# A graph layer on 8 cores: the node layers of batch 6 moved behind the last edge product, and a shorter norm

## What was changed

Four things are changed.

- The first node product of batch 6 stands behind tile 10 of batch 7 instead of tile 6, and its relu moves with it. Its other two products stand behind the last edge product: layer 2, then layer 1 of batch 7, then the output of batch 6, then layers 2 and output of batch 7. ScalarE's order follows.
- The norm takes r, ScalarE's reciprocal root of 4(s/64 + eps), for the sum of squares s, and VectorE makes the result by one Newton step, r(3 - 4(s/64 + eps)r^2), in place of a root, a reciprocal, a Newton step on the root, and a second reciprocal. VectorE has four steps in place of five. The function that is called at the start on a dummy is changed with it.
- The last product of a group of two batches, the output by the factor of each node, is one operation on 128 columns in place of two on 64.
- The sum of squares and the root have two buffers in SBUF, by turns, where the root lay in PSUM before. So ScalarE's squares of a group wait for the norm of the group before the last, no longer for the last.

```diff
--- before.py
+++ after.py
@@ -38,8 +38,9 @@
 PACK_CHUNK, X_CHUNK, NAT_CHUNK = 9, (11, 21, 36), (16, 32, 48, 56, 60)
 ADD_EYE = 15
 PE_NODE = (6, 10, 13)
+PE_SIX, ACT_SIX = 10, 6
 ACT_BIAS, ACT_PREP, ACT_NODE, ACT_ROOT = (0, 6), (2, 1), (3, 5), 6
-DVE_NORM = (29, 30, 30, 31, 31)
+DVE_NORM = (29, 30, 31, 31)
 
 
 def build_gnn(nc, x_ones, adj_t, adj_rows, adj_n, adj_first, pack, edge_pack, node_pack, out_pack, out):
@@ -94,12 +95,13 @@
         node1 = sb("node1", [H, 2 * N])
         node2 = sb("node2", [H, 2 * N])
         squares = sb("squares", [N, 2, F])
-        total = sb("total", [N, 2])
+        total_of = sb("total", [N, 2, 2])
+        root_of = sb("root", [N, 2, 2])
         var4 = sb("var4", [N, 2])
-        inv2 = sb("inv2", [N, 2])
-        std = sb("std", [N, 2])
+        error = sb("error", [N, 2])
         rstd = sb("rstd", [N, 2])
-        quarter_eps = sb("quarter_eps", [N, 1])
+        four_eps = sb("four_eps", [N, 1])
+        less_eps = sb("less_eps", [N, 2])
         y_out = sb("y_out", [N, 2, 2, F])
         root_in = sb("root_in", [N, 1])
         ones = nc.const_aps.tensor(1.0, [H, 2 * N], BF16)
@@ -189,15 +191,17 @@
 
             return (act_bank if g == LAST else node_bank)[:, 0:2 * N]
 
+        def layer_done(g, layer):
+
+            order = [(h, k) for h in range(LAST) for k in range(3)]
+            order.insert(order.index((LAST - 1, 2)), (LAST, 0))
+            order += [(LAST, 1), (LAST, 2)]
+            return order.index((g, layer)) + 1
+
         def dev_ps(g):
             if g == LAST:
                 return z_of(ALL)[:, HALF, 0:2 * F]
             return node_bank[:, 2 * N:2 * N + 2 * F]
-
-        def std2(g):
-            if g == LAST:
-                return z_of(ALL)[:, HALF + 1, 0:2]
-            return node_bank[:, 2 * N + 2 * F:2 * N + 2 * F + 2]
 
         def freed(tile, half):
 
@@ -313,7 +317,7 @@
         @block.scalar
         def _(act):
             act.wait_ge(root_in_set, 1)
-            nc.scalar.activation(root_in[:], root_in[:], ACT.Sqrt)
+            nc.scalar.activation(root_in[:], root_in[:], ACT.Abs_reciprocal_sqrt)
 
             def first_y():
                 for j in ACT_FIRST:
@@ -373,23 +377,24 @@
             def node_relu(g, layer):
                 dst, bias = ((node1, b_n1), (node2, b_n2))[layer]
                 cols = len(GROUPS[g]) * N
-                act.wait_ge(node_mm, 3 * g + layer + 1)
+                act.wait_ge(node_mm, layer_done(g, layer))
                 nc.scalar.activation(dst[:, 0:cols], node_ps(g)[:, 0:cols], ACT.Relu, bias=bias
                                      ).then_inc(node_act, 1)
 
-            def root(g):
+            def roots(g):
                 size = len(GROUPS[g])
-                act.wait_ge(node_mm, 3 * g + 3)
-                if g:
-                    act.wait_ge(norm_step, NORM * g)
+                total, root = total_of[:, g % 2], root_of[:, g % 2]
+                act.wait_ge(node_mm, layer_done(g, 2))
+                if g >= 2:
+                    act.wait_ge(norm_step, NORM * (g - 1))
                 for k in range(size):
                     ins = nc.scalar.activation(squares[:, k, :], dev_ps(g)[:, k * F:(k + 1) * F], ACT.Square,
                                                accum_out=total[:, k:k + 1])
                 ins.then_inc(squared, 1)
                 act.wait_ge(squared, g + 1)
                 act.wait_ge(eps_set, 1)
-                nc.scalar.activation(std2(g)[:, 0:size], total[:, 0:size], ACT.Sqrt, bias=quarter_eps[:],
-                                     scale=0.25 / F).then_inc(root_done, 1)
+                nc.scalar.activation(root[:, 0:size], total[:, 0:size], ACT.Abs_reciprocal_sqrt,
+                                     bias=four_eps[:], scale=4.0 / F).then_inc(root_done, 1)
 
             act.wait_ge(vu_done, 1)
             nc.scalar.activation(first_vu[:].rearrange("p s n -> p (s n)"), first_ps, ACT.Copy
@@ -404,10 +409,12 @@
                         relu_y(n)
                     if b and p == 0:
                         save_firsts(b - 1)
-                    if b in ends and p in ACT_NODE:
+                    if b in ends and ends[b] < LAST - 1 and p in ACT_NODE:
                         node_relu(ends[b], ACT_NODE.index(p))
+                    if b == B - 1 and p == ACT_SIX:
+                        node_relu(LAST - 1, 0)
                     if b in ends and p == ACT_ROOT and ends[b] < LAST - 1:
-                        root(ends[b])
+                        roots(ends[b])
                     if (b, p) in ACT_VU:
                         save_vu(ACT_VU.index((b, p)))
                     if (b, p) == ACT_ROWS:
@@ -420,16 +427,18 @@
                         if tile == ALL - END:
                             save_firsts(B - 1)
                         sum_firsts(tile)
+            node_relu(LAST - 1, 1)
             node_relu(LAST, 0)
-            root(LAST - 1)
+            roots(LAST - 1)
             node_relu(LAST, 1)
-            root(LAST)
+            roots(LAST)
 
         @block.vector
         def _(dve):
             nc.vector.memset(zeros[:], 0.0).then_inc(zeros_set, 1)
             nc.vector.memset(root_in[:], 1.0).then_inc(root_in_set, 1)
-            nc.vector.memset(quarter_eps[:], 0.25 * LN_EPS).then_inc(eps_set, 1)
+            nc.vector.memset(less_eps[:], -4.0 * LN_EPS)
+            nc.vector.memset(four_eps[:], 4.0 * LN_EPS).then_inc(eps_set, 1)
 
             dve.wait_ge(early_done, 1)
             for j in DVE_FIRST:
@@ -475,30 +484,34 @@
 
             def norm(g, step):
                 size = len(GROUPS[g])
+                total, root = total_of[:, g % 2], root_of[:, g % 2]
                 if step == 0:
                     dve.wait_ge(squared, g + 1)
-                    for k in range(size):
-                        ins = nc.vector.tensor_scalar(var4[:, k:k + 1], total[:, k:k + 1], 0.25 / F, 0.25 * LN_EPS,
-                                                      ALU.mult, ALU.add)
+                    ins = nc.vector.scalar_tensor_tensor(out=var4[:, 0:size], in0=total[:, 0:size], scalar=-4.0 / F,
+                                                         in1=less_eps[:, 0:size], op0=ALU.mult, op1=ALU.add)
                 if step == 1:
                     dve.wait_ge(root_done, g + 1)
-                    ins = nc.vector.reciprocal(inv2[:, 0:size], std2(g)[:, 0:size])
+                    dve.wait_ge(norm_step, NORM * g + 1)
+                    for k in range(size):
+                        ins = nc.vector.scalar_tensor_tensor(
+                            out=error[:, k:k + 1], in0=var4[:, k:k + 1], scalar=root[:, k:k + 1],
+                            in1=root[:, k:k + 1], op0=ALU.mult, op1=ALU.mult)
                 if step == 2:
                     dve.wait_ge(norm_step, NORM * g + 2)
-                    for k in range(size):
-                        ins = nc.vector.scalar_tensor_tensor(
-                            out=std[:, k:k + 1], in0=var4[:, k:k + 1], scalar=inv2[:, k:k + 1],
-                            in1=std2(g)[:, k:k + 1], op0=ALU.mult, op1=ALU.add)
+                    ins = nc.vector.scalar_tensor_tensor(
+                        out=rstd[:, 0:size], in0=error[:, 0:size], scalar=3.0, in1=root[:, 0:size],
+                        op0=ALU.add, op1=ALU.mult)
                 if step == 3:
                     dve.wait_ge(norm_step, NORM * g + 3)
-                    ins = nc.vector.reciprocal(rstd[:, 0:size], std[:, 0:size])
-                if step == 4:
-                    dve.wait_ge(norm_step, NORM * g + 4)
                     if g >= 2:
                         dve.wait_ge(stored[g % 2], DMA * (g // 2))
-                    for k in range(size):
-                        ins = nc.vector.tensor_scalar(y_out[:, g % 2, k, :], dev_ps(g)[:, k * F:(k + 1) * F],
-                                                      rstd[:, k:k + 1], None, ALU.mult)
+                    if size > 1:
+                        ins = nc.vector.tensor_tensor(
+                            y_out[:, g % 2, 0:size, :], dev_ps(g)[:, 0:size * F].rearrange("p (k f) -> p k f", k=size),
+                            rstd[:, 0:size].unsqueeze(2).to_broadcast([N, size, F]), op=ALU.mult)
+                    else:
+                        ins = nc.vector.tensor_scalar(y_out[:, g % 2, 0, :], dev_ps(g)[:, 0:F], rstd[:, 0:1], None,
+                                                      ALU.mult)
                 ins.then_inc(norm_step, 1)
 
             for b in range(B):
@@ -630,10 +643,15 @@
                         vu_products(PE_VU.index(tile))
                     if tile == PE_ROWS:
                         bias_rows()
-                    if b in ends and t in PE_NODE:
+                    if b in ends and ends[b] < LAST - 1 and t in PE_NODE:
                         node_product(ends[b], PE_NODE.index(t))
-            for layer in range(3):
-                node_product(LAST, layer)
+                    if b == B - 1 and t == PE_SIX:
```

(6 more changed lines are left out.)

## The program it belongs to

```python
def layer(x, adj, W_e1, b_e1, W_e2, b_e2, W_n1, b_n1, W_n2, b_n2, W_out, b_out):
    innode = jnp.broadcast_to(x[:, None, :, :], (x.shape[0], n, n, x.shape[-1]))
    outnode = jnp.broadcast_to(x[:, :, None, :], (x.shape[0], n, n, x.shape[-1]))
    e_in = jnp.concatenate([innode, outnode], axis=-1)
    node2edge = jax.nn.relu(e_in @ W_e1 + b_e1)
    edge2edge = jax.nn.relu(node2edge @ W_e2 + b_e2)
    out = jnp.einsum('bij,bijh->bjh', adj, edge2edge)
    out = jax.nn.relu(out @ W_n1 + b_n1)
    out = jax.nn.relu(out @ W_n2 + b_n2)
    return jnp.concatenate([x, out], axis=-1) @ W_out + b_out

x = x + layer(x, adj, ...)
m, v = jnp.mean(x, axis=-1, keepdims=True), jnp.var(x, axis=-1, keepdims=True)
return (x - m) / jnp.sqrt(v + 1e-5)
```

## Baseline

| what | value |
| --- | --- |
| measured time, median of 3 (range) | 247.78 us (247.65 to 248.28) |
| time of the profiled execution | 247.68 us |
| its span, slowest of 8 cores | 245.9 us (244.3 to 245.9) |
| busy: TensorE, VectorE, ScalarE, GpSimd | 239.5, 235.5, 233.6, 223.9 us |
| mean granted TensorE clock | 0.990 to 0.993 of full speed |
| edge products (line 567) in the chain that ended last | 88% |
| busy in 229 to 236 us (7.00 us): TensorE, VectorE, ScalarE | 7.00, 6.53, 7.00 us |
| busy in 236 to 240 us (4.00 us): TensorE, VectorE, ScalarE | 2.94, 3.90, 3.28 us |
| start and duration of the last edge operation of VectorE (line 470) | 239.49 us, 0.35 us |
| ScalarE, node relu of batch 7, layer 1 (line 377), start and duration | 240.48 us, 0.37 us |
| ScalarE, squares of batch 6 (line 386) | 240.74 us |
| ScalarE, root of batch 6 (line 391), start and duration | 241.08 us, 0.27 us |
| ScalarE, node relu of batch 7, layer 2 (line 377), start | 241.42 us |
| ScalarE, squares of batch 7, start; product of batch 6 on VectorE (line 500), start and duration | 242.41 us; 242.03 us, 0.28 us |

### Profiler output for the unedited kernel

One profiled execution on the slowest core, in us unless ns is written; L12 is line 12 of the kernel. 1 busy time (PEld: TensorE's weight loads), 2 busy tenths in 40 slices (PEclk: granted clock), 3 DMA queues, 4 the chain that ended last, 5 costly groups with the idle time before them and its releaser, 6 DMA issues.

```text
span 245.9 us, 3895 instructions; the slowest of 8 cores (244.3 to 245.9 us)
## 1 busy us (share of the span) xinstructions
PE 239.5 (97%) x618; PEld 115.0 (47%) x618; DVE 235.5 (96%) x1318; ACT 233.6 (95%) x917; POOL 223.9 (91%) x77
## 2 busy tenths in 40 slices
PE   8999999999999999999999999999999999999982
PEld 7545444444444454544444445444444445444451
DVE  3999999999999989999999999999999999999993
ACT  3989999999999999999999999999999999999992
POOL 1999999999999999999999999999999999999200
PEclk9999999999999999999999999999999999999997
DMA  5999999999999999999999999989999999400000
GB/s 157 293 311 333 352 325 339 334 328 335 349 324 323 342 324 311 328 342 350 339 301 366 327 337 357 340 225 313 349 321 327 327 362 313 162 7 3 0 0 11
DMA packets 12763, 68.78 MB, mean 280 GB/s; under 512 B 2427, under 2 KB 3778, under 8 KB 5314
## 3 DMA queue, kind: packets, MB, share of 16 engines
q1 hardware_dynamic: 12738, 68.53, 84.4%
HBM read 68.26 MB, written 0.26 MB: 279 GB/s over the span
## 4 chain that ended last, share of the span: by engine, by line
PE 95%; DVE 2%; issue 1%; ACT 0%; ACTq 0%
PE z_ps L567 88%; PE z_ps L564 1%; PE node_bank L536 1%; PE z_ps L619 1%; DVE z_ps L470 1%; DVE prod L470 1%; PE node_bank L614 1%; PE node_bank L605 1%; PE node_bank L601 1%; PE node_bank L597 1%; PE node_bank L577 1%; PE node_bank L523 0%; ACT squares L386 0%; DVE y_out L500 0%; PE act_bank L601 0%
## 5 line engine op out<-in xcount | busy, mean ns | idle before, releaser
L567 PE MATMUL z_ps<-y_ring,edge_sb 128*128 128x512 f32 x506 | 221.1, 594 | 0.0
L300 POOL TENSOR_TENSOR y_ring<-vu 128x2048 f32<-128x2048 f32 x56 | 200.1, 3601 | 0.0
L470 DVE SCALAR_TENSOR_TENSOR prod<-z_ps,neg_b_e,adj_wide 128x256 f32<-128x256 f32 x392 | 168.7, 485 | 2.2 <-issue 1.8
L567 PEld LDWEIGHTS z_ps<-y_ring,edge_sb 128*128 128x128 f32 x506 | 96.0, 191 | 113.6 <-issue 99.5
L337 ACT ACTIVATE y_ring<-y_ring 128x2048 f32<-128x2048 f32 x62 | 122.6, 1978 | 1.1 <-POOL y_ring L300 0.7
L347 ACT ACTIVATE prod<-prod 128x128 f32<-128x128 f32 x392 | 109.4, 390 | 2.0 <-DVE z_ps L470 1.1
L347 ACT ACTIVATION_READ_ACCUMULATOR prod<-prod 128x1 f32 x392 | 84.3, 251 | 0.0
L470 DVE SCALAR_TENSOR_TENSOR z_ps<-z_ps,neg_b_e,adj_wide 128x128 f32<-128x128 f32 x240 | 75.6, 360 | 0.0
L470 DVE DVE_READ_ACCUMULATOR z_ps<-z_ps,neg_b_e,adj_wide 128x1 f32 x240 | 35.3, 147 | 0.0
L470 DVE DVE_READ_ACCUMULATOR prod<-z_ps,neg_b_e,adj_wide 128x1 f32 x392 | 34.6, 88 | 0.0
L300 POOL TENSOR_TENSOR y_ring<-first_vu 128x2048 f32<-128x2048 f32 x6 | 21.4, 3610 | 5.3 <-ACT first_vu L395 5.3
(11 more groups left out here) (72 smaller groups left out, 55.7 us busy)
## 6 DMA issues: line engine op xcount, KB each, us to landing
adj_wide<-adj_t SPq DMA_DIRECT2D x40, 1024.0 KB, 26.9
adj_wide<-adj_rows SPq DMA_DIRECT2D x18, 1024.0 KB, 27.4
adj_wide<-adj_first SPq DMA_DIRECT2D x12, 512.0 KB, 12.6
adj_nat<-adj_n SPq DMA_DIRECT2D x3, 128.0 KB, 27.6
x_sb<-x_ones SPq DMA_DIRECT2D x3, 65.0 KB
out<-y_out SPq DMA_DIRECT2D x3, 64.0 KB, 23.1
node_sb<-node_pack SPq DMA_DIRECT2D x1, 161.0 KB, 23.1
adj_nat<-adj_n SPq DMA_DIRECT2D x2, 64.0 KB, 22.9
```

Source lines behind the costliest of these rows:

```text
L300: nc.gpsimd.tensor_tensor(y, each_v, each_u, ALU.add).then_inc(y_sum, 1)
L470: ins = nc.vector.scalar_tensor_tensor(out=prod[:, tile % P_RING, n:last + 1, :] if paired(tile, n) else e, in0=e, scalar=neg_b_e2[:], in1 ...
L567: nc.tensor.matmul(rows(z), w_e2, rows(y), start=True, stop=True).then_inc(z_ready, 1)
```

## Timing with the edit

New time over old: 1.067, so slower.

The kernel after the change takes 264.69 us (median of 4 runs, 264.55 to 264.70), beside 248.03 us for the kernel before in the same comparison (four runs, 247.65 to 249.50, the three told above among them). The ratio is 1.067, with a 95% interval of 1.064 to 1.071: 16.7 us slower. The forecast was 247.25 us, between 246.8 and 247.9.

A forecast was written before the change was run, and what follows sets the result against it. TensorE was taken to bound the edge stage, with VectorE nearly as full. Terms of -0.5 + 0.15 - 0.05 - 0.15 us summed to about -0.55 us, giving 247.25 us, between 246.8 and 247.9 us.

The forecast's parts named there:

- the norms inside the stream get cheaper on VectorE: Norms inside the edge stage: less VectorE work, but no gain in time where TensorE leads.
- a second function table for the reciprocal root: ScalarE reloading tables around each root, six or more times: 250 us or more; slower by over 0.3% had chance 0.10.
- Moving batch 6's products out of the stream: Last 17 us of the edge stage: 0.61 us leaves TensorE's stream, so the last edge operation ends 0.5 us earlier.
- The tail: Behind the last edge operation: terms of +0.15 us for delayed batch 7, -0.05 for its squares, -0.15 for the norm.
- the shorter norm: Last norm in the tail: two steps where three stood, 0.50 us with gaps in place of 0.65, 0.15 us less.
- earlier squares of batch 7: Tail: batch 7's squares no longer wait for batch 6's last product, worth under 0.1 us, entered as -0.05.
- a relu that batch 6's squares and root delay: Tail, ScalarE: batch 6's squares and root, about 0.25 us later, precede the last relu, delaying batch 7 by 0.15 us.

## Review

### Why the prediction was wrong

**The main cause.** The change is 16.7 us slower because the first step of its norm is one VectorE operation with both tensor inputs in SBUF (the sums and a tile of eps), put three times into a stream in which GpSimd adds without a pause. It takes 10.15, 5.23 and 5.26 us there, and 0.16 us in the tail, where GpSimd is idle; the first step of the kernel before took 0.21 us. Put alone into the kernel before, on another chip, it took that from 249.79 to 265.65 us. With a first step of one tensor input and the intermediates in PSUM, so that no operation of the norm has two inputs in SBUF, the rest of the change took 249.09 us; this is called the repaired kernel here. With the first step mended alone the kernel still took 263.54 us, since the next step with two SBUF inputs waited in its place. With GpSimd made to pause for it, the same operation took 1.4 us in sum for the three, and the kernel 250.13 us. In the change the wait ends with GpSimd's run: at 102.79, 164.83 and 226.90 us on the slowest core, against run ends at 102.77, 164.81 and 226.88 us.

The Trainium skill's page "SBUF — State Buffer", in its section "Who interferes with whom", says that a VectorE instruction with two SBUF inputs contends with a GpSimd instruction that reads SBUF, as its second input comes through the read interface that both share. The runs agree: 0.16 us with GpSimd idle, up to 10.15 us with it busy. Its section "SBUF: two separate sides" says that whichever of the two starts first gets the shared pair of ports for the whole instruction, while the other blocks. Read as a wait for the addition that is running, that would be at most 3.6 us here. The trace differs: the longest wait on the slowest core went on over two ends of additions to the end of the third, and the measurement decides.

**The step of the prediction that failed** is the sentence that the norms inside the stream get cheaper on VectorE and that this buys nothing where TensorE leads. It priced the new steps by their size, about 0.2 us, and took VectorE's part of the norm for a matter off the critical path. They were not cheaper: the three first steps took 20.6 us, where those before took 0.6. VectorE had no slack of that size: when the first stall had begun, at 92.64 us, TensorE went on for 4.2 us into the three PSUM tiles, to 96.79 us, and then stood for 6.95 us. The prediction went by the engine, operation and shape of each row, not by where its inputs lie. The kernel before had the hint: its Newton step read the root from the PSUM bank of the node layers, and each other step had one tensor input.

**The way to a slower result that the prediction named**, a second function table for the reciprocal root, did not occur. The trace after has a single table load, of 1.28 us at the start, and ScalarE's busy time moved from 233.6 to 233.9 us. The root took 0.29 to 0.30 us in the tail, for 0.27 us of the square root before. The time came out on the slow side by another way, which the prediction did not name.

**Moving batch 6's products out of the stream, forecast to bring the last edge operation forward by 0.5 us.** The step that could be read held: in the repaired kernel the idle time of VectorE ahead of the last but one tile fell from 0.47 to 0.02 us in the chain of waits. Its gain in time is not shown: the last edge operation ended between 238.0 and 239.9 us on the cores of the kernel before and, on another chip, between 238.5 and 241.3 us in the repaired one.

**The tail, forecast as 0.05 us less in sum** (0.15 us less by the shorter norm, 0.05 by earlier squares of batch 7, 0.15 more by a relu that batch 6's squares and root delay). It was undersized. From the last edge operation to the last output the repaired kernel takes 3.88 to 3.89 us on all cores, and the kernel before 4.15 to 4.42 us, so 0.3 to 0.5 us less. The shorter norm gave 0.19 us: 0.46 us from the start of its second step to the last product, where the three steps before took 0.65. The squares of batch 7 start 0.48 us after the last product of TensorE does, for 0.57 before. These two, 0.19 and 0.09 us, make up the 0.26 us between the slowest cores (4.15 and 3.89 us) within the rounding. The rest goes with TensorE's clock: on the six cores of the kernel before that took 4.30 us or more the last product took 0.69 us, at a granted clock of 0.50 where it was read, and on the other two, as on every core of the repaired kernel, 0.43 or 0.44 us. Whether the change bears on that is not shown. The 0.15 us of delay by batch 6's squares and root did not appear: the last relu of ScalarE still started 1.47 us after the last layer-1 product (241.44 to 242.91 us), as before (239.95 to 241.42 us). In the change as it stands the tail took 4.46 us on five cores and 3.89 to 3.93 us on three; on the slowest core, a granted clock of 0.50 made two products 0.80 and 0.69 us long in place of 0.49 and 0.43.

**The loss was paid by TensorE in two ways.** On the slowest core it stood for 12.6 us ahead of edge products, and was busy for 4.4 us more on the same instructions. When it worked again after the first stand, of 6.95 us, its granted clock was half for about 4 us. Behind the next two waits of VectorE, in which TensorE stood for 2.10 and 3.13 us, this core stayed at full clock; but on another core a last stand of 3.15 us was followed by a granted clock of 0.50 from 227 to 232 us. So the same wait does not cost the same on every core.

**What stays open.** Why the wait does not end with the addition that is running. On one core of the change the second wait ended after 0.95 us with an addition (at 161.44 us), while GpSimd's run went on, and the error step then waited for the next one to end:

```profile
160.49 0.95 DVE L490 SCALAR_TENSOR_TENSOR var<-total,less_eps 128x2 f32<-128x2 f32 x1
...
162.18 2.96 DVE L496 SCALAR_TENSOR_TENSOR error<-var,root 128x1 f32<-128x1 f32 x2
```

Inside a run each addition starts about 0.04 us before the one ahead of it ends, here at 161.39 us against 161.43 us as well. So this overlap alone does not keep the operation out, an end of an addition sometimes suffices, and the runs do not show what decides it.

### What to carry to other kernels

Before rewriting a small VectorE operation, look where each of its tensor inputs lies and whether GpSimd is busy beside it: with two inputs in SBUF, an operation of 0.16 us here took 5 to 10 us. Three ways out were measured. One is to keep one of the inputs in PSUM, another to use immediates in place of a constant tile (both together gave 249.09 us here), and the third to make GpSimd wait for the operation (250.13 us). Mending one such operation is not enough if the next has two SBUF inputs too. An instruction whose duration is tens of times that of the same one elsewhere, as here, can be a wait inside the instruction: it showed as busy time and not as idle time (0.0 us ahead of the three long ones), so a list of waits does not have it, and the ends of another engine's instructions are where to look.

### What was not expected of the hardware

- The operation with two SBUF inputs waited through several GpSimd additions running back to back, 10.15 us with three of them to end, and ended 0.02 us after the last. One of 24 such waits ended with an addition inside the run.
- Operations with one SBUF and one PSUM input (the edge operations, 0.48 us for 256 columns), and those that read a column in SBUF by a pointer besides (0.22 us for 128x1), ran beside GpSimd without such a wait.
- GpSimd itself kept its pace: its additions took 3.60 us before and 3.61 us after.
- A stand of TensorE of 3.1 us was followed by half the clock on one core and by full clock on another, in the same execution.
